# 416 queries of the second counted batch ahead of the branch, and the order of the steps behind the branch written out as a table

**Profile.** The page is one execution under the profiler, slowest core; times in us unless marked ns, Lnnn a source line. Parts: engine busy times, 40 slices in busy tenths (PEclk is TensorE's granted clock), DMA queues, the critical chain, the costliest instruction groups (busy, mean ns, idle before and its releaser), DMA issues.

```text
span 574.3 us, 8815 instructions; the slowest of 8 cores (571.7 to 574.3 us)
## 1 busy us (share of the span) xinstructions
PE 544.9 (95%) x3202; PEld 347.2 (60%) x3202; DVE 385.0 (67%) x688; ACT 331.4 (58%) x506; POOL 270.9 (47%) x223
## 2 busy tenths in 40 slices
PE   8899999999999999899898899999999998999997
PEld 7644556545655555344555445456667787888886
DVE  5668766887578656968677775884733366966565
ACT  3456655665476545545365656757466656655553
POOL 3167563757264646564232012505334455566663
PEclk9999999999999999899999999999999999999999
DMA  7028043002000000000000000000000000000000
GB/s 179 9 75 257 2 125 113 1 1 73 2 2 1 0 1 1 1 1 1 1 2 0 2 1 1 1 1 1 0 1 2 1 1 0 3 18 2 0 1 26
DMA packets 11474, 13.06 MB, mean 23 GB/s; under 512 B 1408, under 2 KB 8992, under 8 KB 11424
## 3 DMA queue, kind: packets, MB, share of 16 engines
q1 hardware_dynamic: 11424, 12.41, 7.5%
HBM read 11.86 MB, written 0.55 MB: 22 GB/s over the span
## 4 chain that ended last, share of the span: by engine, by line
PE 63%; DVE 19%; ACT 7%; issue 7%; POOL 3%; DMA 1%; SPq 0%; ACTq 0%; POOLq 0%; DVEq 0%
PE ring L1452 36%; PE O L1452 15%; PE Y L1452 9%; DVE nm L1160 4%; DVE nm L1287 3%; ACT th L1042 1%; DVE th L1363 1%; PE Y L1566 1%; ACT nrm L912 1%; DVE st L1122 1%; POOL rstd L795 1%; DVE qk L1154 1%; DVE acc L1422 1%; POOL hs L864 1%; ACT Pt L1004 1%
## 5 line engine op out<-in xcount | busy, mean ns | idle before, releaser
L864 POOL TENSOR_TENSOR hs<-hs,th 128x512 f32<-128x512 f32 x63 | 93.2, 1488 | 96.1 <-DVE th L1363 96.1
L1452 PE MATMUL O<-Pt,V 128*64 128x512 f32 (+1 forms) x512 | 98.4, 609 | 0.0
L941 ACT ACTIVATE Pt<-ring 128x1024 f32<-128x1024 f32 x64 | 65.4, 1022 | 55.9 <-PE ring L1452 54.5
L1363 DVE SCALAR_TENSOR_TENSOR th<-th,ring 128x512 f32<-128x512 f32 x64 | 43.9, 686 | 74.2 <-ACT th L1042 73.8
L1452 PE MATMUL ring<-hT,w 128*128 128x512 f32 (+1 forms) x336 | 89.0, 406 | 1.2 <-DVE hT L1149 0.8
L809 POOL TENSOR_TENSOR PS<-PS,Pt 128x1024 f32<-128x1024 f32 x32 | 77.1, 2408 | 25.7 <-ACT Pt L941 23.7
L1452 PE MATMUL ring<-qk 64*128 64x512 f32 x512 | 83.6, 424 | 5.8 <-DVE nm L1160 4.0
L1287 DVE TENSOR_REDUCE nm<-ring 128x2 f32<-128x1024 f32 x64 | 76.0, 1220 | 19.4 <-PE ring L1452 19.1
L1160 DVE TENSOR_REDUCE nm<-ring 128x2 f32<-128x1024 f32 x64 | 75.6, 1221 | 19.7 <-PE ring L1452 19.4
L1004 ACT ACTIVATE Pt<-ring 128x1024 f32<-128x1024 f32 x64 | 65.2, 1022 | 35.2 <-PE ring L1452 34.9
L1039 ACT ACTIVATE hs<-ring 128x512 f32<-128x512 f32 x63 | 37.6, 597 | 64.3 <-PE ring L1452 64.2
(11 more groups left out here) (208 smaller groups left out, 759.1 us busy)
## 6 DMA issues: line engine op xcount, KB each, us to landing
wgu<-wgu SPq DMA_DIRECT2D x8, 512.0 KB, 8.1
wd<-wd SPq DMA_DIRECT2D x8, 256.0 KB, 8.6
biasd<-tabx SPq DMA_DIRECT2D x1, 2048.0 KB, 12.8
xin<-x SPq DMA_DIRECT2D x4, 256.0 KB, 3.9
Pt<-wqkv SPq DMA_DIRECT2D x3, 256.0 KB, 5.9
out<-acc SPq DMA_DIRECT2D x4, 128.0 KB, 2.3
Pt<-wmod SPq DMA_DIRECT2D x2, 128.0 KB, 5.1
Pt<-wmod SPq DMA_DIRECT2D x1, 256.0 KB, 6.7
```

The costliest lines, as they stand in the source:

```text
L864: pool.tensor_tensor(hs[:, turn(ph, n), :], hs[:, turn(ph, n), :], th[:, n % 2, :], ALU.mult).then_inc(hs_up.sem, 1)
L941: act.activation(Pt[:, jc, :, :], unit(ph, "sc0", p, jc)[:, :, :], EXP, scale=SCALE0).then_inc(p0_up.sem, 1)
L1363: dve.scalar_tensor_tensor(th[:, n % 2, :], th[:, n % 2, :], 1.0, unit(ph, "gu", n)[:, 0, :], ALU.add, ALU.mult).then_inc(gs_up.sem, 1)
L1452: return pe.matmul(o, lhsT, rhs, start=start, stop=stop, **k)
```

**Timings so far.**

| | us |
|---|---|
| time before, median of 3 runs | 575.28 (575.02 to 575.42) |
| span of the profiled execution | 574.3 |
| TensorE (PE) busy in it | 544.9 (95%) |
| VectorE (DVE) busy | 385.0 (67%) |
| ScalarE (ACT) busy | 331.4 (58%) |
| GpSimd (POOL) busy | 270.9 (47%) |
| share of the chain that ended last: PE, DVE, ACT, issue, POOL | 63%, 19%, 7%, 7%, 3% |

**Computes.**

```python
def layer0_attention(h):                       # 8 heads of 64, softmax over 512 keys
    attn = softmax(einsum('bhid,bhjd->bhij', q, k) * SCALE)
    return einsum('bhij,bhjd->bhid', attn, v) @ Wout + bout

def layer0_experts(hs):                        # hs: all 16*512 tokens in order, 8 experts, C = 100
    probs = softmax(hs @ w_gate)
    best = argmax(probs, axis=1)
    mask = one_hot(best, 8)
    locations = cumsum(mask, axis=0) - 1
    mask = mask * (locations < C)              # only the first 100 tokens of an expert
    ...                                        # one expert matrix for all, times the gate

h = layernorm(x) * (1 + ca) + sa
x = x + ga * layer0_attention(h)
h = layernorm(x) * (1 + cb) + sb
x = x + gb * layer0_experts(h)
...                                            # layer 1: 16 heads of 8 with a position bias,
                                               # then 8 dense experts 128 -> 512 -> 128 with silu
```

**Change tried.** For batch 1 only the first 416 of the 512 queries are projected, scored, exponentiated, summed and multiplied with V (ph.nq); the keys, the values and the row maxima keep 512. The gate still takes 512 tokens, and a mask on the last block of 128 drops the rows from 32 on from the count. On the long path, batch 1 is run again and counts the rest. The steps from the first scores of the last batch on (on the short path, all behind the branch), until now made by path_steps, come from the table TAIL: the same steps in another order, "a" for batch 2 and "b" for batch 3. The ring's tiles follow the new order.

```diff
--- before.py
+++ after.py
@@ -15,6 +15,7 @@
 OWN = BATCHES // CORES
 BEFORE = BATCHES - OWN
 EARLY = 2
+PART = 416
 B = BEFORE + OWN
 P = 128
 NC = S // P
@@ -39,6 +40,52 @@
 NF = E1 * FC
 WARM, WARM_VE, WARM_RSTD, WARM_HT = 16, 6, 4, 4
 LATE1 = ((), (0,), (1, 2), (3,), (4, 5), (6,), (7,), ())
+
+
+TAIL = """
+b.sc0.0.0 b.sc0.0.1 b.max0.1.0 b.max0.1.1 b.sum0.0.1 a.pv0.3.2 b.max0.1.2 a.pv0.3.3 a.z0.3 b.max0.1.3
+b.sc0.0.2 a.zt.3 b.sc0.0.3 b.mt0.1 a.rzb.3 a.rz0.3 b.proj0.2 b.sum0.0.2 a.out0 b.v0.0 b.v0.1 b.pv0.0.0
+a.ln.1 b.pv0.0.1 b.max0.2.0 b.sum0.0.3 b.sc0.1.0 b.sc0.1.1 b.pv0.0.2 b.sum0.1.1 b.z0.0 b.zt.0 a.lnb.1
+b.sc0.1.2 b.sum0.1.2 b.rzb.0 b.max0.2.1 b.max0.2.2 b.pv0.0.3 b.sc0.1.3 b.max0.2.3 a.ht.1 b.proj0.3 b.mt0.2
...
+b.pv1.1.3 a.route b.sc1.2.0.0 b.sc1.2.0.1 a.gu.4 b.nat.0 b.d1.1 b.pv1.2.0 b.sc1.2.1.0 b.max1.3.0 a.gu.5
...
+b.norm1.0 b.norm1.1 a.down.23 b.gain1 a.gu.26 a.down.24 b.ln.4 a.gu.27 a.down.25 a.gu.28 a.gu.29 a.down.26
+b.lnb.4.0 b.lnb.4.1 a.down.27 a.gu.30 a.down.28 b.ht.3 a.gu.31 a.down.29 b.gu.0 b.gu.1 a.down.30 a.down.31
...
+b.down.29 b.down.30 b.down.31
+"""
 
 
 def path_steps(total):
@@ -236,7 +283,16 @@
 
     rest, then = mixture[-2:], mixture_steps(last, True)
     steps += mixture[:-2] + [then[0], rest[0], then[1], rest[1]] + then[2:]
-    return steps
+    join = steps.index((last, ("sc0", 0, 0)))
+    tail = [step_of(word, last) for word in TAIL.split()]
+    assert sorted(map(str, tail)) == sorted(map(str, steps[join:]))
+    return steps[:join] + tail
+
+
+def step_of(word, last):
+
+    which, name, *n = word.split(".")
+    return last - (which == "a"), (name, *map(int, n))
 
 
 def mixture_steps(k, twos=False):
@@ -280,6 +336,11 @@
         self.par = k % 2
 
 
+        self.part = k == EARLY - 1
+        self.rest = not self.part and self.col == path.cols[EARLY - 1]
+        self.nq = PART if self.part else S
+
+
 class Path:
 
 
@@ -305,7 +366,7 @@
 
 
 SHORT = Path([*range(EARLY), *range(BEFORE, B)])
-LONG = Path([*range(EARLY), *range(BEFORE, B), BEFORE, *range(EARLY, BEFORE), *range(BEFORE, B)])
+LONG = Path([*range(EARLY), *range(BEFORE, B), EARLY - 1, *range(EARLY, BEFORE), *range(BEFORE, B)])
 JOINED = SHORT.steps.index((EARLY + 1, ("sc0", 0, 0)))
 assert SHORT.steps[:JOINED] == LONG.steps[:JOINED] and (len(LONG.cols) - len(SHORT.cols)) % 6 % 3 == 0
 
@@ -410,6 +471,7 @@
         sm3 = sb("sm3", [P, NC, E1])
         sc4 = sb("sc4", [P, 8, NC])
         cs = sb("cs", [P, NC, E0])
+        rowm = sb("rowm", [P, 2])
         oh = sb("oh", [P, NC, E0])
         ks = sb("ks", [P, S], F32R)
         rz1 = sb("rz1", [P, NC, HG])
@@ -768,6 +830,11 @@
                 pool.memset(rev[:, e:e + 1], float(E0 - e)).then_inc(s_gconst, 1)
             pool.memset(cs[:, 0, :], 0.0).then_inc(s_gconst, 1)
             pool.memset(nm0[:, :, :], 0.0).then_inc(s_gconst, 1)
+            for i in range(2):
+                pool.memset(rowm[:, i:i + 1], float(i)).then_inc(s_gconst, 1)
+            pool.wait_ge(s_gconst, 24)
+            for i in range(2):
+                pool.memset(rowm[0:PART % P, i:i + 1], float(1 - i)).then_inc(s_gconst, 1)
 
             pool.memset(rawt, 0.0).then_inc(s_tab, 1)
 
@@ -798,15 +865,15 @@
 
             def sum0(ph, p, jc):
 
-                t = ph.k
+                t, q = ph.k, slice(0, ph.nq)
                 pool.wait_ge(p0_up.sem, p0_up.at(ph.path, t, NC * p + jc))
                 if jc == 1:
                     pool.wait_ge(z0_ps.sem, z0_ps.at(ph.path, t, p - 1))
-                    pool.tensor_tensor(PS[:, :, :], Pt[:, 0, :, :], Pt[:, 1, :, :], ALU.add
+                    pool.tensor_tensor(PS[:, :, q], Pt[:, 0, :, q], Pt[:, 1, :, q], ALU.add
                                        ).then_inc(ps0_up.sem, 1)
                 else:
                     pool.wait_ge(ps0_up.sem, ps0_up.at(ph.path, t, 3 * p + jc - 2))
-                    pool.tensor_tensor(PS[:, :, :], PS[:, :, :], Pt[:, jc, :, :], ALU.add
+                    pool.tensor_tensor(PS[:, :, q], PS[:, :, q], Pt[:, jc, :, q], ALU.add
                                        ).then_inc(ps0_up.sem, 1)
 
             def gate0(ph):
@@ -938,7 +1005,7 @@
                     k, q = (t, p - 1) if p else (t - 1, PAIRS - 1)
                     act.wait_ge(pv0_ps.sem, pv0_ps.at(ph.path, k, NC * q + jc))
                     act.wait_ge(ps0_up.sem, ps0_up.at(ph.path, k, 3 * q + max(jc - 1, 0)))
-                act.activation(Pt[:, jc, :, :], unit(ph, "sc0", p, jc)[:, :, :], EXP,
+                act.activation(Pt[:, jc, :, 0:ph.nq], unit(ph, "sc0", p, jc)[:, :, 0:ph.nq], EXP,
                                scale=SCALE0).then_inc(p0_up.sem, 1)
 
             def pv0(ph, p, jc):
@@ -953,7 +1020,7 @@
             def z0(ph, p):
                 act.wait_ge(z0_ps.sem, z0_ps.at(ph.path, ph.k, p))
                 act.wait_ge(o0_up.sem, o0_up.at(ph.path, ph.k, p - 1))
-                act.activation(rz0, unit(ph, "z0", p)[:, 0, :], COPY).then_inc(zc_up.sem, 1)
+                act.activation(rz0[:, 0:ph.nq], unit(ph, "z0", p)[:, 0, 0:ph.nq], COPY).then_inc(zc_up.sem, 1)
 
             def rzb_step(ph, p):
 
@@ -1238,7 +1305,18 @@
                 dve.wait_ge(gate0_ps.sem, gate0_ps.at(ph.path, t))
                 u = unit(ph, "count")
                 choose(u[:, 0, 0:NC * E0].rearrange("p (c e) -> p c e", c=NC), (ph.path, t))
-                dve.tensor_reduce(cs[:, 1, :], oh[:, :, :].rearrange("p c e -> p e c"), X, ALU.add).then_inc(A.sem, A.add())
+                if ph.part:
+
+                    dve.wait_ge(s_gconst, 26)
+                    dve.tensor_scalar(oh[:, NC - 1, :], oh[:, NC - 1, :], rowm[:, 0:1], None, ALU.mult
+                                      ).then_inc(A.sem, A.add())
+                    dve.wait_ge(A.sem, A.n)
+                if ph.rest:
+                    dve.tensor_scalar(cs[:, 1, :], oh[:, NC - 1, :], rowm[:, 1:2], None, ALU.mult
+                                      ).then_inc(A.sem, A.add())
+                else:
+                    dve.tensor_reduce(cs[:, 1, :], oh[:, :, :].rearrange("p c e -> p e c"), X, ALU.add
+                                      ).then_inc(A.sem, A.add())
                 dve.wait_ge(A.sem, A.n)
                 dve.scalar_tensor_tensor(cs[:, 0, :], cs[:, 1, :], valid[:, ph.col:ph.col + 1], cs[:, 0, :],
                                          ALU.mult, ALU.add).then_inc(counts_up.sem, 1)
@@ -1248,7 +1326,7 @@
                 dve.wait_ge(full_ps.sem, full_ps.at(ph.path, ph.k))
                 dve.tensor_reduce(sc4[:, 0, 0:1], unit(ph, "full")[:, 0, 0:E0], X, ALU.min).then_inc(A.sem, A.add())
                 dve.wait_ge(A.sem, A.n)
-                dve.scalar_tensor_tensor(flag[:, :], sc4[:, 0, 0:1], float(CAP), valid[:, EARLY:EARLY + 1],
+                dve.scalar_tensor_tensor(flag[:, :], sc4[:, 0, 0:1], float(CAP), valid[:, EARLY - 1:EARLY],
                                          ALU.is_lt, ALU.mult).then_inc(flag_up.sem, 1)
 
             def pos(ph):
@@ -1541,12 +1619,13 @@
                 u = claim(ph, "proj0", p)
                 pe.wait_ge(hhi_up[0].sem, hhi_up[0].at(ph.path, t))
                 cols = [slice(512 * k + 128 * p, 512 * k + 128 * p + 128) for k in range(2)]
+                n = [ph.nq, S]
                 for k in range(2):
-                    mm(u[:, k, :], w0[:, 0, cols[k]], hT[:, 0, :], stop=False)
-                    mm(u[:, k, :], w0[:, 1, cols[k]], hT[:, 0, :], start=False, stop=False)
+                    mm(u[:, k, 0:n[k]], w0[:, 0, cols[k]], hT[:, 0, 0:n[k]], stop=False)
+                    mm(u[:, k, 0:n[k]], w0[:, 1, cols[k]], hT[:, 0, 0:n[k]], start=False, stop=False)
                 pe.wait_ge(hlo_up[0].sem, hlo_up[0].at(ph.path, t))
                 for k in range(2):
-                    i = mm(u[:, k, :], w0[:, 0, cols[k]], hT[:, 1, :], start=False)
+                    i = mm(u[:, k, 0:n[k]], w0[:, 0, cols[k]], hT[:, 1, 0:n[k]], start=False)
                 i.then_inc(proj0_ps.sem, 1)
 
             def max0(ph, p, k):
@@ -1574,14 +1653,14 @@
                 u = claim(ph, "sc0", p, jc)
                 pe.wait_ge(m0_up.sem, m0_up.at(ph.path, t, p))
                 pe.wait_ge(lo0_up.sem, lo0_up.at(ph.path, t, p))
-                c = slice(jc * P, (jc + 1) * P)
+                c, q = slice(jc * P, (jc + 1) * P), slice(0, ph.nq)
                 for kl, ql in ((0, 0), (0, 1), (1, 0)):
                     for h in range(2):
                         r = slice(64 * h, 64 * h + 64)
-                        mm(u[:, h, :], qk[r, b, kl, 1, c], qk[r, b, ql, 0, :], start=kl == ql, stop=False)
+                        mm(u[:, h, q], qk[r, b, kl, 1, c], qk[r, b, ql, 0, q], start=kl == ql, stop=False)
                 for h in range(2):
                     r = slice(64 * h, 64 * h + 64)
-                    i = mm(u[:, h, :], onesr[r, :], mrow[r, b, :], start=False)
+                    i = mm(u[:, h, q], onesr[r, :], mrow[r, b, q], start=False)
                 i.then_inc(sc0_ps.sem, 1)
 
```

(47 more changed lines are left out.)

**Outcome.** Faster: a run takes 2.9% less time than it did.

| kernel | time, us | kernel before, same chip, us | ratio, 95% interval |
|---|---|---|---|
| the change | 558.72 | 575.35 | 0.9713 (0.9702 to 0.9725) |

The change takes 16.6 us off (575.35 - 558.72). The profiled execution spans 557.4 us.

The account below looks back on a forecast made before the run. Where batch 1 runs, TensorE was taken as the limit, though not alone (busy 19.45 of 20 us). Shorter batch and table gave 575.3 - 5.5 - 7 = 562.8 us, predicted as 563 us, range 551 to 573 us.

Parts of the forecast that it names:

- two terms: The forecast's savings: 5.5 us for the shorter batch 1, and 7 us for the table's order behind the branch.
- the guess of 2 to 4% of the stretch: Behind the branch, some 270 us: an order fitted to TensorE's waits may save 2 to 4%, counted as 7 us.
- the windows with visible idle time: Behind the branch: TensorE idle for 1.7, 2.3 and 2.1 us in three windows of 20 us, taken as waits to win back.
- counted with 5.5 us: Batch 1: about 8 us less TensorE work as upper bound, some turning into waits for unchanged maxima, so 5.5 us saved.
- eight matmuls at 0.161 us: Batch 1 scores: eight matmuls a step at 0.161 us, 18.75% narrower, lose 3.9 us over 16 steps.
- adds a few tenths on VectorE, hidden: Batch 1: the mask on the counts adds a few tenths on VectorE, hidden, so no cost in the sum.
- the last stretch: The last 60 us of the kernel: solid matmul work that gains nothing.
- The other side: In-order engines wait for ring tiles freed later: a tenth more over 120 us costs 12 us, ending at 581.8; slower 0.09.
- The assumption that 928 counted queries fill every expert: At the branch: 928 counted queries still fill every expert, so the short path is taken.

**Why the prediction was right, and which of its terms were wrong.**

The forecast was 563 us (551 to 573) and faster; measured were 558.72 us against 575.35 us, a ratio of 0.9713 (0.9702 to 0.9725). The sum held because two terms missed on opposite sides, which is luck.

The main cause of the outcome is the table. With the table alone, and 512 queries as before, the kernel took 0.9770 (0.9736 to 0.9803) of the time of before, 13.2 us less; with the shorter batch alone it took 0.9978 (0.9958 to 0.9999), 1.3 us less. The forecast gave the table 7 us. The mechanism was right, waits won back and no work removed, and the size was half of what came: the guess of 2 to 4% of the stretch was taken from TensorE's idle time and its few matmuls in single windows, not from the chain of work that ended last. With the table cut off at the step route of batch a (the expert weights of its mixture), and the old order from there on, the kernel took 0.9848 of the time of before; the 7.8 us from there to 0.9713 are won where the mixture of batch a is mixed into layer 1 and the layer norms of batch b: from the products of that step to the first product of the last expert of batch a it takes 97.8 to 99.2 us with the old order and 89.2 to 89.3 us with the new one. In the first of these places TensorE stands for some 80% of the chain that ended last with the old order, and for all of it with the new one; in the second the part of the chain without TensorE shrinks from 33.6 to 16.9 us. How the 7.8 us are shared between the two was not measured. With the table only up to the step out0 of batch b (the output product of its layer 0) the kernel took 0.9888, 5.2 us less than with the shorter batch alone. The forecast looked for the gain in the windows with visible idle time; the first of these places showed 0.3 to 1.0 us of it in 20 us in the kernel before (TensorE busy for 19.72 us from 400 to 420 us, for 18.96 us from 420 to 440 us).

The shorter batch was counted with 5.5 us: 8 us of TensorE's work as an upper bound, less waits for the maxima. The work that fell away was 6.6 us by the timelines. The six score matmuls of a step went from 0.96 to 0.83 us, its two matmuls that bring in the maxima from 0.40 to 0.35, eight records of the products with V from 1.94 to 1.62, four of the sums from 1.03 to 0.87, and the six projection matmuls of a pair of heads, of which three are narrower, from 1.64 to 1.51. The forecast took eight matmuls at 0.161 us for the scores of a step; two of them make the maxima and keep 512 columns, and the scores and products fell by 14 and 16%, not by the 18.75% of the columns. TensorE's waits for the maxima in this batch did grow, from 0.7 to 1.6 us. That leaves 5.7 us, and just ahead of the place where it was lost again the kernel led by 5.5 us (TensorE's first matmuls for the next batch at 170.80 instead of 176.29 us, medians of the cores). At the branch 0.8 us of it were left, and with the shorter batch alone 1.3 us arrived. The step that failed is the sentence that the mask on the counts "adds a few tenths on VectorE, hidden". Its 0.23 us put VectorE's subtraction for the next batch 0.16 us behind the start of a GpSimd addition, where it had been 0.12 us ahead; the subtraction took 2.73 us instead of 0.63 us, TensorE stood idle for 2.78 us on every core, and on seven of eight cores its granted clock then fell, to 0.50 for some 6 us on the slowest core. With the shorter batch alone, and the mask moved behind that subtraction, the kernel took 0.9904 (0.9883 to 0.9925) of the time of before on another chip, 5.5 us less. That it is the forecast term to the tenth is luck: the interval is 4.3 to 6.7 us, and the moved mask still cost TensorE a wait of 1.0 us.

That the last stretch gains nothing was right: from the first product of the last expert of batch a, through the mixture of batch b, to the last product it takes 80.6 us before and 81.4 us after. The other side, waits for ring tiles that come free later, didn't come about; in the stretch where the mixture of batch a meets layer 1 of batch b the chain holds TensorE alone. The assumption that 928 counted queries fill every expert held: the profile shows one short path, with no further batches counted.

**What to carry to other kernels.**

Where one list of steps feeds several in-order engines, look at the chain of work that ended last and not only at TensorE's idle time: a stretch in which it was busy for 95 to 99% still gave some of the 7.8 us, after steps that pass a buffer through two other engines were set further apart. An instruction of 0.2 us on VectorE isn't free for being short; see what GpSimd starts beside it, on which side of that start the next instruction falls, and who waits for it. When two changes go in together, run each alone: here a part that gave 1.3 us of its 5.5 hid behind one that gave 13.

**What the runs showed of the hardware that was not expected.**

A shift of some 0.3 us between VectorE and GpSimd cost 2.1 us on the one and 2.4 us on TensorE, the same on all eight cores; it is no jitter. When VectorE was first, it was GpSimd's addition that grew, from a mean of 2.41 to 2.75 us. A very short instruction is held up as well: the mask on 128x8 numbers, which takes 0.23 us alone, took 2.39 us when it started 0.01 us behind such an addition.

A pause of TensorE of 2.78 us was followed by half the clock on seven of eight cores, and not on core 7. With the shorter batch alone, on another chip, four of eight cores kept the clock behind the same pause.

On the chip on which the table was run alone TensorE's granted clock also fell where it was busy throughout. Two windows of the kernel with the table alone, on its slowest core:

```profile
500.00:520.00 20.00, 20.00 (x113) 17.88 (x112) 13.17 (x22) 10.76 (x20) 12.32 (x9) 0.88 0.01 2
520.00:540.00 20.00, 20.00 (x114) 17.87 (x113) 9.98 (x20) 10.77 (x20) 11.77 (x9) 0.88 0.00 1
```

At a granted clock of 0.88 it does 113 matmuls in 20 us, where the kernel with both parts, on its own chip, does 124 and 125 at 1.00. This may be why the table alone came out a little short; that was not tried.
